# Where the turn of x stands in the queues of TensorE and ScalarE in a cross-attention stage

## What was changed

Two calls change their place. On TensorE the turn of x for element n+1 stood between the turn of the first probabilities and the join of element n-1; it becomes the opening part of `front`, behind the join. On ScalarE `take_x`, the copy of the turned x, stood ahead of `soften(1, n)`, the exponential of the second half of heads; it now stands behind it. No operation is added or removed.

```diff
--- before.py
+++ after.py
@@ -904,15 +904,14 @@
         pe.sem_inc(scores_ready, 2)
         pe.sem_inc(probs_turned, 4)
 
-        def turn_rows(j, n, i, begin=False):
+        def front(j, n, i, begin=False):
+
             pe.wait_ge(rows_in[j], 32 * i + 32)
             if not begin:
                 pe.wait_ge(heads_t_ready, n)
             for c in range(DC):
                 last = pe.transpose(banks[:, TURN, c * P:(c + 1) * P], x_in[j][:, c * P:(c + 1) * P], k.ident)
             last.then_inc(x_turned, 1)
-
-        def front(j, n, begin=False):
             if not begin:
                 pe.wait_ge(qk_read, n)
             for m in range(DC):
@@ -1003,12 +1002,10 @@
             if prev:
                 turn_heads(1 - j, n - 1, 1)
             turn_probs(0, n)
-            if more:
-                turn_rows(1 - j, n + 1, i + 1)
             if prev:
                 join(1 - j, n - 1, 1)
             if more:
-                front(1 - j, n + 1)
+                front(1 - j, n + 1, i + 1)
             else:
                 pe.wait_ge(qk_read, B)
                 k.open_attend("pe", pe)
@@ -1027,8 +1024,7 @@
             if not more:
                 k.open_attend("pe", pe)
 
-        turn_rows(0, 0, 0, True)
-        front(0, 0, True)
+        front(0, 0, 0, True)
         scores(0, 0, 0, True)
         in_steps(step, pe)
         turn_heads(1, B - 1, 0)
@@ -1096,9 +1092,9 @@
             if prev:
                 back(1 - j, n - 1)
             collect(0, n)
+            soften(1, n)
             if more:
                 take_x(1 - j, n + 1)
-            soften(1, n)
             if more:
                 round_part(1 - j, n + 1, 0)
                 take_qk(1 - j, n + 1)
```

## The computation

```python
# x: (16, 128, 256), ctx_1024: (16, 128, 256), H = 16 heads of 16
x = _layernorm(x + mix(x))
q = split_heads(x @ Wq + bq)
k = split_heads(ctx_1024 @ Wk + bk)
v = split_heads(ctx_1024 @ Wv + bv)
p = softmax(einsum('bhqd,bhkd->bhqk', q, k) / sqrt(16), axis=-1)
x = _layernorm(x + merge_heads(einsum('bhqk,bhkd->bhqd', p, v)) @ Wo + bo)
x = _layernorm(x + attention_and_experts(x))
```

## Baseline

| | before |
|---|---|
| median of 3 runs | 1186.56 us (1186.15 to 1186.77) |
| the profiled execution's own time | 1186.15 us |
| its span | 1184.4 us |
| PE busy | 965.9 us, 82% |
| DVE busy | 959.6 us, 81% |
| ACT busy | 751.3 us, 63% |
| POOL busy | 601.2 us, 51% |
| mean granted TensorE clock | 0.918 |

### One profiled run, no edit

How to read it: one execution, slowest core, us unless ns; L and a number is a source line. 1 busy time by engine, 2 the same in 40 slices (tenths; PEclk the granted TensorE clock), 3 DMA queues, 4 the chain that set the end, 5 groups by cost and what they waited for, 6 DMA issues and landing times.

```text
span 1184.4 us, 24715 instructions
## 1 busy us (share of the span) xinstructions
PE 965.9 (82%) x7366; PEld 744.0 (63%) x7367; DVE 959.6 (81%) x2172; ACT 751.3 (63%) x1885; POOL 601.2 (51%) x639
## 2 busy tenths in 40 slices
PE   0495877635999999958999999983799999999991
PEld 0342433324777777745666667662799999999990
DVE  6859999997889999866999998867577777777773
ACT  4964434314989899834666777651477777777773
POOL 2859776863444444421557667751544444434333
PEclk9897988867989999887999999996899999999995
DMA  5860010131333333226122112111122222222224
GB/s 191 346 224 6 0 36 1 35 115 59 117 120 120 120 120 120 91 66 242 46 93 72 59 49 72 67 63 38 32 42 44 38 40 44 38 40 38 40 32 151
DMA packets 53493, 96.77 MB, mean 82 GB/s; under 512 B 9840, under 2 KB 41584, under 8 KB 52928
## 3 DMA queue, kind: packets, MB, share of 16 engines
q1 hardware_dynamic: 45328, 83.35, 20.2%
q0 software_dynamic: 8112, 12.78, 6.1%
HBM read 66.37 MB, written 29.74 MB: 81 GB/s over the span
## 4 chain that ended last, share of the span: by engine, by line
PE 44%; DVE 34%; issue 9%; POOL 4%; ACT 4%; DMA 4%; DVEq 0%; SPq 0%; POOLq 0%; ACTq 0%
PE banks L2170 15%; PE banks L2180 10%; DVE mix_sums L685 4%; DVE carry L672 2%; DVE carry L675 2%; DVE peak L1190 2%; PE banks L1456 2%; DVE whole_stat L241 2%; DVE whole_stat L240 2%; PE banks L1471 2%; PE banks L1434 1%; PE banks L1479 1%; PE banks L1426 1%; DVE top L655 1%; PE banks L2153 1%
## 5 line engine op out<-in xcount | busy, mean ns | idle before, releaser
L2270 DVE SCALAR_TENSOR_TENSOR expert_gate<-banks,expert_steps,expert_chunk 128x128 f32<-128x128 f32 x546 | 164.8, 346 | 76.8 <-ACT expert_chunk L2230 58.2
L2170 PE MATMUL banks<-expert_parts,levels 128*128 128x128 bf16 x3276 | 197.0, 220 | 1.0 <-ACT expert_parts L2225 1.0
L2170 PEld LDWEIGHTS banks<-expert_parts,levels 128*128 x3276 | 189.1, 98 | 6.8 <-issue 1.2
L2234 ACT ACTIVATE silu<-expert_gate,expert_steps 128x128 f32<-128x128 f32 x273 | 109.6, 402 | 77.8 <-DVE expert_gate L2270 76.0
L488 PE MATMUL banks<-x_turned,w_rkv 128*128 128x512 f32 (+1 forms) x192 | 102.6, 695 | 39.6 <-DVE weight L666 35.6
L2180 PE MATMUL banks<-down,up 128*128 x546 | 134.9, 387 | 0.0
L2341 POOL DMA_INDIRECT summed_d<-expert_y,expert_target x39 | 62.5, 1602 | 126.6 <-ACT expert_y L2240 123.6
L2230 ACT COPY expert_chunk<-banks 128x256 f32<-128x256 f32 x273 | 99.7, 366 | 14.6 <-PE banks L2170 12.9
L2180 PEld LDWEIGHTS banks<-down,up 128*128 128x128 f32 x546 | 97.6, 190 | 10.4 <-issue 0.4
L488 PEld LDWEIGHTS banks<-x_turned,w_rkv 128*128 128x128 f32 x192 | 42.2, 226 | 97.3 <-issue 92.9
L1155 POOL TENSOR_TENSOR whole<-whole_level,whole_stat 128x896 bf16<-128x896 f32 x32 | 53.2, 1684 | 97.8 <-DVE whole_level L1230 97.8
(11 more groups left out here) (265 smaller groups left out, 2419.1 us busy)
## 6 DMA issues: line engine op xcount, KB each, us to landing
whole_raw<-in_weight_jobs SPq DMA_DIRECT2D x16, 896.0 KB, 4.9
levels_d<-whole_t SPq DMA_DIRECT2D x16, 448.0 KB, 2.8
levels<-levels_d SPq DMA_DIRECT2D x16, 448.0 KB, 3.7
raw<-in_weight_jobs SPq DMA_DIRECT2D x6, 896.0 KB, 4.7
numbers_d<-turned SPq DMA_DIRECT2D x6, 896.0 KB, 7.3
down<-in_weight_jobs SPq DMA_DIRECT2D x5, 896.0 KB, 7.5
normed_d<-normed_parts SPq DMA_DIRECT2D x16, 192.0 KB, 1.9
attend_w<-numbers_d SPq DMA_DIRECT2D x3, 896.0 KB, 6.6
```

The source lines that it names most:

```text
L2170: last = pe.matmul(banks[:, at, (m * DC + c) * ROWS:(m * DC + c + 1) * ROWS], levels[:, bass.ds(expert * (2 * JOB) + (m * JOB + (f * DC + ...
L2234: act.activation(silu[slot(j, f)][:, :], gate[slot(j, f)][:, 0, :], ACT.Silu, scale=steps[j][:, 0, 0, f:f + 1]).then_inc(silu_ready, 1)
L2270: last = dve.scalar_tensor_tensor(out=gate[slot(j, f)][:, m, :], in0=halves(at)[:, m, 1, :], scalar=steps[j][:, m, 1, f:f + 1], in1=chunk[ ...
```

## Measured

New time over old: 1.0058, so slower.

| | before | after |
|---|---|---|
| median of 5 runs | 1186.15 us (1184.3 to 1186.77) | 1193.7 us (1192.43 to 1196.24) |
| ratio to before | | 1.0058 (95% interval 1.0046 to 1.0069) |
| span of the profiled execution | 1184.4 us | 1188.2 us |
| mean granted TensorE clock | 0.918 | 0.918 |
| 300 to 480 us: busy PE, DVE, ACT | 167.74, 163.11, 161.02 us | 165.74, 158.53, 157.62 us |

The kernel became slower, by 7.5 us between these medians and by 6.9 us (5.5 to 8.2) by the ratio, with a median of 1192.5 us over all 34 runs of the changed kernel, and so by about half of the forecast 14.3 us. The execution of which the profile is shown took 1189.91 us and was the fastest of the 34.

The account below looks back on a forecast made before the run. VectorE was taken to set the pace in cross-attention, with a step of 14.02 us. A delay of 0.95 us in 15 steps adds 14.3 us to 1186.6 us, giving 1200.9 us, range 1197 to 1204.5 us.

Parts of the forecast that it names:

- forecast 14.3 us: Cross-attention stage: loss over the whole kernel, 0.95 us in each of 15 of the 16 steps.
- The path to v: Cross-attention step: later x_t copy delays the q matmuls, then the V matmuls, so v_ones starts 0.95 us later.
- the earlier join is worth nothing: TensorE's join comes 0.25 us earlier without gain, as its reader on VectorE starts only at 364.64 us.
- The term of a step: Each cross-attention step: v_ones starts at about 367.3 us instead of 366.34, 0.95 us later.
- TensorE's idle time: Before the q matmuls: TensorE reaches them at about 363.9 us and stands idle some 1.1 us for the copy.
- The multiplication by 15: The change acts in 15 of the 16 cross-attention steps, so 15 x 0.95 = 14.3 us.
- idle time of TensorE was said to be able only to add: TensorE's new idle time could lower its clock somewhat and add a few microseconds to the kernel.

## Review

### Why the prediction was right in its direction and wrong in its size

**What happened.** On ScalarE the copy of the turned x was put behind the 1.06 us exponential of the second half of heads. TensorE's q matmuls wait for that copy, and behind them in its queue stand the V matmuls and the first scores, both of which VectorE, the engine that sets the pace, needs soon. That wait is the main cause of the loss: with the order of the changed kernel kept, but q projected from the transposed context, which is there already, a step at full clock went back from 14.65 to 14.01 us, as before, and the kernel took 1187.44 us, against 1193.7 us for the changed kernel. By the ratios to the kernel before the loss fell from 6.9 to 2.1 us (0.9 to 3.4); the cause of these 2.1 us is open. Only the move on ScalarE matters: alone it gave 1192.87 us, while the move on TensorE alone gave 1186.4 us.

**The path to v was the right one.** The prediction said that the copy had used a gap of ScalarE, that it would now end behind the exponential, that TensorE would stand idle for it, and that VectorE would take v later. The chain of waits after shows just that: `probs` (VectorE's subtraction ahead of the exponential), the copy `x_t`, the q matmuls, the V matmuls, and `v_ones`, with which VectorE takes v. It also said that the earlier join is worth nothing, which the run with only the turn of x moved bears out.

**The term of a step was mis-sized.** The prediction put 0.95 us on each step; at full clock it was 14.65 less 14.01, so 0.64 us. It added whole durations where the records overlap. The forecast was built on the step in which `probs` of the second half starts at 362.29 us (timeline of the kernel before, 362 to 378 us):

```profile
362.29 1.22 DVE L1193 TENSOR_TENSOR probs<-banks,peak 128x1024 f32<-128x1024 f32 x1
```

Counted from the start of `probs`, it had `v_ones` 5.01 us later (362.29 to 367.3), and the trace after shows 4.69 us (379.12 to 383.81). Of the 0.32 us between them 0.10 us is the start of the copy, which comes at 381.34 while the exponential's record runs from 380.38 to 381.44. Another 0.09 us is the copy itself, which took 0.35 us where the forecast had 0.44 us up to the q matmuls. The last 0.13 us is the way from the end of the copy to `v_ones`, where the V matmuls start at 382.74 while the record of the q matmuls ends at 382.91. TensorE's idle time, forecast as some 1.1 us, was 0.81 us in a step at full clock. The Trainium skill, page "ScalarE: Activation LUTs", section "What ACT_TABLE_LOAD costs", says that back-to-back ACTIVATEs overlap by about 93 ns; this trace, with 0.10 us between the ACTIVATE of the exponential and the COPY behind it, agrees.

**The multiplication by 15 failed as well.** The price of a step was taken for all 15 steps alike, and idle time of TensorE was said to be able only to add. But within this stage TensorE is granted half its clock in stretches of some 3 to 4 us, before and after the change. In the kernel before such a stretch mostly lengthens the step; in the changed kernel a large part of it falls into a time that TensorE would have waited for x anyway. Windows of one step each show it, first the kernel before, then the changed one (us from the start, length, PE busy, PEld, DVE, ACT, POOL, granted clock, DMA share, GB/s):

```profile
394.38:409.36 14.98, 14.11 (x102) 11.62 (x100) 13.06 (x21) 12.91 (x32) 7.50 (x8) 0.89 0.36 121
...
423.95:437.97 14.02, 12.90 (x102) 10.38 (x100) 13.04 (x22) 12.83 (x32) 6.28 (x7) 1.00 0.36 121
```

```profile
309.21:324.27 15.06, 14.06 (x102) 11.70 (x100) 13.12 (x21) 13.08 (x32) 6.63 (x7) 0.89 0.36 121
...
443.23:457.90 14.67, 14.15 (x102) 11.39 (x100) 13.03 (x21) 12.98 (x32) 6.61 (x7) 0.88 0.36 121
428.58:443.23 14.65, 12.92 (x102) 10.32 (x100) 13.03 (x21) 12.87 (x32) 6.60 (x7) 1.00 0.36 121
```

A granted clock of 1.00 is the level of 2.4 GHz, and in the other windows part of the step ran at 1.2 GHz. Before, the slower window is 0.96 us longer than the one at full clock. Of the two slower ones after the change, the first is 0.41 us longer, with the stretch at the same place in the step (some 8.2 us behind `v_ones`), and the second only 0.02 us, with the stretch 0.8 us earlier, though each has 1.1 to 1.2 us more of busy matmul time. Over all steps with such a stretch behind the first step, the price is 0.58 to 1.66 us before, 0.86 us in the mean, and 0.02 to 0.60 us after, 0.29 us in the mean. TensorE's wait for x shows where the rest goes: in the full-clock steps of the changed kernel behind the first two it is 0.80 to 0.82 us, and in the eight with a stretch 0 to 0.20 us.

Steps run from one `v_ones` to the next, 15 intervals. The stretches are counted behind the first step, which has a longer one, of some 7 us, in every trace. The last column is the length of all 15 less 15 times the step at full clock:

| kernel | step at full clock | all 15 | stretches at half clock | what they and the first step add |
|---|---|---|---|---|
| before | 14.01 us | 215.87 us | 7 | 5.72 us |
| x turned behind the join only | 14.01 us | 217.48 us | 7 | 7.33 us |
| changed order, q projected without x | 14.01 us | 217.43 us | 7 | 7.28 us |
| changed kernel | 14.65 us | 222.06 us | 8 | 2.31 us |
| copy behind the exponential only | 14.65 us | 221.71 us | 7 | 1.96 us |
| copy behind the roundings too | 15.68 us | 235.53 us | 7 | 0.33 us |

The more TensorE waits for x, the less its slow stretches cost. So in these traces the stage grew by 15 x 0.64 = 9.6 us less the 3.4 us (5.72 less 2.31) that the wait takes in, 6.2 us in all. The 3.4 us is the value of one pair of traces: the three kernels with a step of 14.01 us differ among themselves by 1.6 us. The runs give 6.9 us, with an interval of 5.5 to 8.2 us. The profiled executions differ by only 3.8 us, as 2.5 us came back behind this stage in that one execution, where the granted clock from 520 to 560 us was 0.83 against 0.70 before:

```profile
520.00:560.00 40.00, 26.96 (x115) 17.57 (x115) 28.29 (x68) 12.83 (x39) 8.49 (x8) 0.83 0.59 213
```

The share of the slow stretches is read from these traces and not shown by an experiment of its own, which would have to fix when they come. The six traces order as the reading has it.

**What the prediction had too simple.** It let the delay reach VectorE in one way, by the wait for v. There are two. With v taken behind two reductions of 2.0 us on VectorE the changed kernel still took 1191.96 us, while the same move cost the kernel before nothing (1186.09 us): the peak then waited for the scores instead, 0.84 us of idle time in a step where the changed kernel has none. From the q matmuls to the end of the scores TensorE works with hardly a gap, and in the changed kernel these scores end at 446.21 + 1.13 = 447.34 us, just ahead of the peak at 447.43 us. The Trainium skill, page "PSUM — Partial Sum Buffer", section "Engine vs sequencer instructions", says that matmuls start and complete in program order; these traces agree, as with the q matmuls held for 0.81 us by x the V matmuls, which do not read x at all, start at 442.17 us, 1.00 us behind the start of the q matmuls.

### What to carry to other kernels

Before a small copy is moved behind a long operation, ask which queue waits for it and what else stands behind that waiter: here 0.35 us of copy behind a 1.06 us exponential cost 0.64 us in a step at full clock, and it was free in the gap that ScalarE had before. When a wait of the pacing engine is taken away and the time stays, look for a second wait that was hidden behind it, and run the same edit on the kernel before as a control. A new wait can cost less over many steps than its price in one, where the waiting engine is slow from time to time and part of that slowness hides in it. Size a step from starts to starts, not by adding durations.

### What the runs showed of the hardware

Steps of the same work differ mostly by the granted clock: 14.01 us at full clock, 14.59 us and more with one stretch of 3 to 4 us at half clock, and up to 16.17 us with two of them, in kernels whose TensorE does not wait for x. There 7 such stretches and the first step added 5.72 to 7.33 us, so some 0.8 to 1.0 us a stretch. They added 2.31 us for 8 where TensorE waits 0.8 us for x in a step at full clock, and 0.33 us for 7 where it waits 1.8 us. What a slow stretch costs thus depends on the wait that it falls into, which the prediction had left out.
